# A decoder's six layers as one run of units, with the feed-forward laid into the following group

## What was changed

The six layers become one run of 192 units, without a drain between layers. A step is now numbered by layer `l`, group `g` and place `k` (0 to 7) in the group; the feed-forward of group `g - 1` is laid into steps 3 to 7 of group `g`:

- step 3: a DMA shifts four batches of `x` into `lnz`, and VectorE takes the statistics
- step 4: VectorE normalises, TensorE transposes into bank 0, ScalarE evicts twice
- step 5: all six hidden products in a row: block 0 in banks 0 and 1, block 1 in banks 5 and 6 (those of the weighted values), block 2 in banks 3 and 4 (the scores'); three gelus on ScalarE and three gated products on VectorE
- steps 6 and 7: the product with `W2`, two batches each, in the free half of the bank of the output projection, and the residual

`Wqkv` in its split form, `Wo` and the rotation table are kept twice, for the layer at hand and the next, whose weights are split in step 2 of each group. The bias `b2` becomes one more row of `W2` against a row of ones, so GpSimd's addition of it is gone; so are the matmuls that shifted `x` and the evictions of their result. GpSimd, not VectorE, makes the low part of the transposed input. ScalarE loads the gelu table in step 5 and the other table in step 6 of each group; the exponential of one unit is done a step early so that none falls between. The layers are written out one after the other; inside a layer, group 0 is written out and groups 1 to 3 are a loop.

```diff
+def stream(eng, body):
+    for l in range(LAYERS):
+        for k in range(UPER):
+            body(l, 0, k, lambda lag: l > 0 or k - lag >= 0, l > 0)
+        with eng.Fori(1, GROUPS) as g:
+            for k in range(UPER):
+                body(l, g, k, lambda lag: True, True)
+    for k in range(UPER):
+        body(LAYERS, 0, k, lambda lag: k - lag < 0, True)
...
+        FA, FG = (bank[0], bank[5], bank[3]), (bank[1], bank[6], bank[4])
+        YF = TB_[:, D:3 * D]
...
+            def load_z(ff):
+                b = bass.ds(ff.batch, G)
+                sp.dma_start(lnz[:, :, 0:64], x[:, b, 0:64]).then_inc(ld_z, 16)
+                sp.dma_start(lnz[1:P, :, 64:128], x[0:P - 1, b, 64:128]).then_inc(ld_z, 16)
...
+                if k == 3 and ffn:
+                    sp.wait_ge(u_y, nu(Unit(l, g, -1)))
                     sp.sem_inc(sp_go, 1)
+                    load_z(Ff(l, g))
...
# VectorE
+            def ff_stats(ff):
+                dve.wait_ge(ld_z, ff.n * 32)
+                for j in range(G):
+                    ins = dve.bn_stats(lnstat[:, j, :], lnz[:, j, :])
...
+            def body(l, g, k, live, ffn):
+                if live(0):
...
+                    rotate(at, 0, QKB[at.half], u_sqa, u_adda, u_rota)
+                    dve.wait_ge(u_ssq, nu(at, 1))
+                    square_sums(at, 0)
+                    rotate(at, 1, QKB[1 - at.half], u_sqb, u_addb, u_rotb)
+                    square_sums(at, 1)
+                if k == 4 and ffn:
+                    norm_apply(Ff(l, g).n + LN_FF, zg, ng)
+                if live(2):
+                    weigh(Unit(l, g, k - 2))
+                if live(1):
+                    row_max3(Unit(l, g, k - 1))
+                    less_max3(Unit(l, g, k - 1))
+                if live(3):
+                    if ffn and k >= 6:
+                        residual_wo(Unit(l, g, k - 3), Ff(l, g), k - 6)
+                    else:
+                        residual_wo(Unit(l, g, k - 3))
...
+                if k == 3 and ffn:
+                    ff_stats(Ff(l, g))
+                if k == 5 and ffn:
                     for j in range(FB):
+                        gated(Ff(l, g), j)
...
# ScalarE, end of the body
+                if k == 2 and l + 1 < LAYERS:
+                    split_wq(l + 1, g)
+                if k == 4 and ffn:
+                    take_xfT(Ff(l, g))
+                if k == 5 and ffn:
+                    if live(1):
+                        exps3(Unit(l, g, k - 1))
+                    act.preload_act_table(ACT.Gelu)
+                    for j in range(FB):
+                        gelu(Ff(l, g), j)
...
# TensorE, in the body
+                    if ffn and k == 6:
+                        pe.wait_ge(f_h, ff.n * FB + (1 - FB))
+                    project_qka(at)
+                if live(1):
+                    if ffn and k == 6:
+                        pe.wait_ge(f_h, ff.n * FB)
+                    mask3(Unit(l, g, k - 1))
...
+                if ffn and k >= 6:
...
+                    mm = down(ff, k - 6)
...
+                if ffn and k == 4:
+                    transpose_xf(ff, at if live(0) else None)
+                if ffn and k == 5:
...
+                    pe.wait_ge(f_split, ff.n)
                     if live(0):
+                        pe.wait_ge(u_v, nu(at))
+                        pe.wait_ge(u_rotb, nu(at))
+                    hidden(ff, 0)
+                    if live(2):
+                        pe.wait_ge(u_o, nu(Unit(l, g, k - 2)))
+                    hidden(ff, 1)
                     if live(1):
+                        pe.wait_ge(u_sub, nu(Unit(l, g, k - 1)))
+                    hidden(ff, 2)
```

More of the change, by code:

```diff
@@ L96, with __init__ @@
 class Unit:
-    def __init__(self, i, k):
-        self.u = i * UPER + k
+    def __init__(self, l, g, k):
+        back = isinstance(g, int) and g == 0 and k < 0
+        self.u = g * UPER + (l * UNITS + k)
         self.half = k % HALVES
-        self.batch = i * 2 + k // HALVES
+        self.beta = g * G + (l * B + k // HALVES)
+        self.batch = B + k // HALVES if back else g * G + k // HALVES
         self.bpair = (k // HALVES) % 2
-        self.vwn = i * 2 + k // 2
-def unit_steps(eng, body, tail, between=None):
-    for k in range(UPER):
[L109 to L116, removed]
+        self.layer = l - 1 if back else l
+class Ff:
+    def __init__(self, l, g):
+        back = isinstance(g, int) and g == 0
+        self.n = g + l * GROUPS
+        self.layer = l - 1 if back else l
+        self.batch = B - G if back else g * G - G
+def stream(eng, body):
[5 more added lines that the diff above has]
+                body(l, g, k, lambda lag: True, True)
+    for k in range(UPER):
+        body(LAYERS, 0, k, lambda lag: k - lag < 0, True)
 def build(nc, t, out):
@@ L406, in nb, with nu, nx, nvw @@
                 return at.batch + (CREDIT + 1 - back)
[L408 to L429, removed]
+        def nu(at, back=0):
+            return at.u + (UCREDIT + 1 - back)
+        def nx(at, ahead):
+            return at.beta + (ahead + 1)
+        def nvw(at, back=0):
+            return at.beta * (16 * NVW) + (1 - back) * 16 * NVW
         @block.sync
@@ new lines, in windows @@
+            def windows(at):
+                sp.wait_ge(u_v, nu(at))
+                sp.sem_inc(sp_go, 1)
+                sp.wait_ge(u_o_ps, nu(at, 2))
+                for e in range(2):
+                    for w in range(WINDOWS):
+                        skip = WINDOW if w == 0 else 0
+                        r0 = e * 2 * WINDOW
+                        sp.dma_start(vw[r0 + skip:r0 + 2 * WINDOW, at.half, w, :, :],
+                                     v3[WINDOW * (w - 1) + skip:WINDOW * (w + 1), at.half, e, :, :]
+                                     ).then_inc(ld_vw[at.half], 16)
@@ new lines, in body @@
+            def body(l, g, k, ffn):
+                at = Unit(l, g, k)
+                first = isinstance(g, int) and g == 0
+                last = isinstance(g, int) and g == GROUPS - 1
+                if first and k == 0 and l + 1 < LAYERS:
+                    sp.wait_ge(wq_split, (l + 1) * QUARTERS)
+                    load_wq(l + 1)
+                if k == 3 and ffn:
+                    sp.wait_ge(u_y, nu(Unit(l, g, -1)))
+                    sp.sem_inc(sp_go, 1)
+                    load_z(Ff(l, g))
+                if l == LAYERS:
+                    return
+                if first and k == 4 and l + 1 < LAYERS:
+                    if l > 0:
+                        sp.wait_ge(u_y, nu(Unit(l, g, -1)))
+                    load_wo(l + 1)
+                windows(at)
+                if at.half == 1 and not (last and l == LAYERS - 1 and k >= G):
+                    sp.wait_ge(x3_ps, nx(at, 2))
+                    sp.sem_inc(sp_go, 1)
+                    sp.wait_ge(f_x, (g + l * GROUPS) * 2 + GROUPS)
+                    sp.sem_inc(sp_go, 1)
+                    b = (g + 1) % GROUPS * G if isinstance(g, int) else g * G + G
+                    load_x(b + k // HALVES, at.bpair)
+                if first and k == UPER - 1:
+                    if l + 1 < LAYERS:
+                        sp.wait_ge(w1_split, l + 1)
+                        load_w1(l + 1)
+                    if l > 0:
+                        sp.wait_ge(u_y, nu(Unit(l, g, 4)))
+                        load_w2(l)
@@ L555, in _ @@
+            for b in range(2):
+                load_x(b, b)
+            for b in range(2):
+                sp.wait_ge(x3_ps, b + 1)
+                load_x(b + 2, b)
+            for l in range(LAYERS):
+                for k in range(UPER):
+                    body(l, 0, k, l > 0)
+                with sp.Fori(1, GROUPS - 1) as g:
                     for k in range(UPER):
-                        body(i, k, True)
+                        body(l, g, k, True)
                 for k in range(UPER):
-                    body(OUTER - 1, k, False)
@@ L687, in _, with xT_low, table @@
+            def xT_low(slot, count):
+                pool.wait_ge(x3_hi, count)
+                pool.tensor_tensor(xTl[:, slot, :], xTf[:, slot, :], xTh[:, slot, :].bitcast(F32),
+                                   ALU.subtract).then_inc(x3_done, 1)
+            def table(l):
+                sc = qks_all[:, l, :, :]
                 for c in range(2):
-                    ins = pool.tensor_tensor(rot_tab[:, c, :, :, :],
+                    ins = pool.tensor_tensor(rot_tab[:, l % 2, c, :, :, :],
@@ L711, in _ @@
-                add_b2(GROUPS - 1)
-                split_wq(l + 1, GROUPS - 2)
-                split_wq(l + 1, GROUPS - 1)
+            def body(l, g, k, live, ffn):
+                first = isinstance(g, int)
+                if k == 5 and ffn:
+                    split_xf(Ff(l, g))
+                if live(0):
+                    at = Unit(l, g, k)
+                    add(at, 0, u_rota, u_sca, u_adda)
+                    add(at, 1, u_rotb, u_scb, u_addb)
```

(215 more changed lines are left out.)

699 lines of the change are left out of this document (201 added, 498 removed).

## The program it belongs to

```python
def shift_tokens(t):
    a, s = jnp.split(t, 2, -1)
    s = jnp.pad(s, ((0, 0), (1, 0), (0, 0)))[:, :-1]
    return jnp.concatenate([a, s], -1)

def ffn_layer(x, g, bln, W1, b1, W2, b2):
    mu = x.mean(-1, keepdims=True)
    var = ((x - mu) ** 2).mean(-1, keepdims=True)
    xn = (x - mu) / jnp.sqrt(var + 1e-05) * g + bln
    hg = xn @ W1 + b1
    a, gate = jnp.split(hg, 2, -1)
    return a * jax.nn.gelu(gate, approximate=False) @ W2 + b2

for i in range(DEPTH):      # 6
    x = attn_layer(shift_tokens(x), Wqkv[i], q_scale[i], k_scale[i], Wo[i]) + x   # 16 heads, windows of 32
    x = ffn_layer(shift_tokens(x), ln_g[i], ln_b[i], W1[i], b1[i], W2[i], b2[i]) + x   # inner width 341
```

## Where the time went without the edit

| what | value |
|---|---|
| median of 3 runs | 2331.21 us (2318.84 to 2333.13) |
| the profiled execution's own time | 2330.82 us |
| its span | 2328.8 us |
| TensorE busy | 1971.4 us (85%) |
| VectorE busy | 1581.5 us (68%) |
| ScalarE busy | 1328.0 us (57%) |
| GpSimd busy | 1137.6 us (49%) |
| mean granted TensorE clock | 0.922 |

### Profiler output for the unedited kernel

How to read it: one execution, slowest core, us unless ns; L and a number is a source line. 1 busy time by engine, 2 the same in 40 slices (tenths; PEclk the granted TensorE clock), 3 DMA queues, 4 the chain that set the end, 5 groups by cost and what they waited for, 6 DMA issues and landing times.

```text
span 2328.8 us, 90880 instructions
## 1 busy us (share of the span) xinstructions
PE 1971.4 (85%) x35138; PEld 1567.2 (67%) x35138; DVE 1581.5 (68%) x3036; ACT 1328.0 (57%) x3174; POOL 1137.6 (49%) x1094
## 2 busy tenths in 40 slices
PE   5699996499976899966999769997689996799974
PEld 3588885377754677755777557776567774577753
DVE  4544445678855788765788657886578875578856
ACT  1255554477743677635777446775367772477741
POOL 1111112566633666626666346664266662466632
PEclk7799998699978999988999989998899997799987
DMA  4000000222211222203222122332032320223210
GB/s 144 3 7 4 4 5 0 62 70 71 71 49 32 71 70 70 72 10 81 67 69 70 38 56 69 71 71 58 7 90 70 71 70 16 68 69 71 69 48 21
DMA packets 169605, 124.50 MB, mean 53 GB/s; under 512 B 56169, under 2 KB 166182, under 8 KB 169254
## 3 DMA queue, kind: packets, MB, share of 16 engines
q1 hardware_dynamic: 169510, 123.05, 21.1%
HBM read 25.38 MB, written 1.05 MB: 11 GB/s over the span
## 4 chain that ended last, share of the span: by engine, by line
PE 52%; issue 27%; ACT 8%; POOL 7%; DVE 1%; POOLq 0%; ACTq 0%; DVEq 0%
PE psum L1637 8%; PE psum L1620 6%; PE psum L1596 5%; PE psum L1549 4%; PE psum L1551 4%; PE psum L1550 4%; PE psum L1574 4%; ACT qkT L1220 3%; PE psum L1628 3%; PE psum L1607 2%; PE psum L1498 2%; PE psum L1505 2%; ACT sq L1215 2%; POOL wl L637 2%; POOL ra L657 2%
## 5 line engine op out<-in xcount | busy, mean ns | idle before, releaser
L657 POOL TENSOR_TENSOR ra<-rt 128x512 f32<-128x512 f32 x384 | 492.5, 1283 | 380.1 <-DVE rt L934 380.1
L934 DVE TENSOR_TENSOR rt<-psum,rot_tab 128x1024 f32<-128x1024 f32 x384 | 468.5, 1220 | 264.1 <-ACT sq L1215 263.8
L665 POOL TENSOR_TENSOR qks<-ra,rn 128x512 f32<-128x512 f32 x384 | 392.4, 1043 | 72.9 <-ACT rn L1256 72.9
L1549 PE MATMUL psum<-wh,xTh 128*128 128x512 f32 x576 | 282.2, 490 | 12.9 <-DVE rt L934 6.5
L1226 ACT ACTIVATE oT<-psum 128x512 f32<-128x512 f32 x192 | 114.8, 598 | 275.0 <-PE psum L1628 275.0
L939 DVE TENSOR_REDUCE ssq<-sq 128x8 f32<-128x512 f32 x384 | 259.6, 676 | 0.0
L1215 ACT ACTIVATE sq<-psum 128x512 f32<-128x512 f32 x384 | 229.6, 598 | 31.9 <-PE psum L1551 16.5
L1574 PE MATMUL psum<-ident,qks 128*128 128x128 f32 x1536 | 240.4, 279 | 8.5 <-POOL qks L665 8.5
L1220 ACT ACTIVATE qkT<-psum 128x512 f32<-128x512 f32 x384 | 230.9, 601 | 13.6 <-PE psum L1574 13.2
L1637 PE MATMUL psum<-wo,oT 128*128 128x128 f32 x1536 | 231.6, 296 | 4.1 <-ACT oT L1226 4.1
L1551 PE MATMUL psum<-wh,xTl 128*128 128x512 f32 x576 | 234.1, 406 | 0.0
(11 more groups left out here) (156 smaller groups left out, 3818.2 us busy)
## 6 DMA issues: line engine op xcount, KB each, us to landing
vw<-v SPq DMA_DIRECT2D x1152, 65.0 KB, 2.0
vw<-v SPq DMA_DIRECT2D x384, 32.5 KB, 1.8
wst<-in_L_ffn_Wqkv SPq DMA_DIRECT2D x28, 256.0 KB, 3.4
wst<-in_L_ffn_Wqkv SPq DMA_DIRECT2D x7, 512.0 KB, 5.7
wo<-in_L_ffn_Wo SPq DMA_DIRECT2D x7, 512.0 KB, 3.9
xin<-x SPq DMA_DIRECT2D x108, 32.0 KB
xin<-x SPq DMA_DIRECT2D x108, 31.8 KB
w1st<-in_L_ffn_W SPq DMA_DIRECT2D x7, 341.0 KB, 4.0
```

Of the source, the lines that this page charges most:

```text
L657: pool.tensor_tensor(halves(ra[:, ab, :]), halves(rt[:, ab, 0, :]), halves(rt[:, ab, 1, :])[:, :, ::-1, :], ALU.add).then_inc(add_done, 1)
L665: pool.tensor_tensor(qks[:, ab, :].rearrange("p (g d) -> p g d", d=DH), ra[:, ab, :].rearrange("p (g d) -> p g d", d=DH), rn[:, ab, :].uns ...
L934: dve.tensor_tensor(rt[:, ab, :, :], qk_bank.unsqueeze(1).to_broadcast([P, 2, HW]), rot_tab[:, :, :, :, :].rearrange("p c a h d -> p c (a ...
L1549: pe.matmul(ps, xh, whi, start=True, stop=False)
```

## Expected

TensorE was taken to set the pace in attention: 24 groups at 69.4 us make 1666 us in place of 1877, a gain of 211; 2331 - 211 + 30 = 2150 us, range 2080 to 2235 us.

## On the chip

Change in run time: +5.0%.

The changed kernel takes 2449.53 us (median of 4 runs, 2438.93 to 2457.81) against 2332.17 us: a ratio of 1.0503, with a 95% interval of 1.0430 to 1.0575. It is slower by 5%, where 2150 us was forecast.

A forecast was written before the change was run, and what follows sets the result against it.

The forecast's parts named there:

- a layer loses 86 us around its feed-forward: Between layers' attention units: drain, feed-forward, reload and fill take 86 of 312.9 us a layer, against 34 us of TensorE work.
- the forecast's sum: Per group of the changed kernel: 56.8 + 8.6 = 65.4 us with TensorE full, 69.4 us with estimated stall.
- the 4 us of stall: Estimated addition per group, for VectorE's little air in a unit, normalisation, statistics behind a transfer, and two ScalarE table loads.
- TensorE goes on at 7.1 us a unit: Inside attention TensorE sets the pace, busy 57.22 of 58 us; a unit takes 7.1 us, 56.8 us a group.
- the transfer and the statistics cost part of 4 us a group: In one unit of each group, statistics behind a transfer of four batches were covered by the estimated 4 us stall.
- the feed-forward's other pieces fit: Each group's feed-forward, laid into eight running units, adds 8.6 us of TensorE work, plus a share of 4 us stall.
- the 12.6 us forecast: What each group was expected to lose to its feed-forward laid into running units; the opposing case said some 22 us.
- the 30 us behind them: After the last unit, the last group's feed-forward runs with nothing to hide it: an estimated 30 us back.
- The way to the other side: Engines' fixed orders make the feed-forward chain stop units: some 22 us lost a group, about 2375 us; slower over 1%, 0.03.

## Review

### Why the prediction was wrong

The forecast was 2150 us, a gain of 181 us, and the kernel became 117 us slower (ratio 1.0503, 1.0430 to 1.0575). The main cause is two losses of about the same size that the change brought in, about 300 us together, which ate a gain that is really there: instructions that TensorE had to wait for, and a transfer that VectorE waited for at the head of its queue. With both taken away the changed kernel was 190 us faster than the old one with the same products.

- **That a layer loses 86 us around its feed-forward, against 34 us of TensorE work, and that laying it into running units gives most of that back: right.** With fewer instructions for TensorE (score and value products four times as wide) and without the transfer that shifts four batches for the feed-forward, the changed kernel took 2037.7 us, against 2228.2 us for the old order with the same wide products: 190 us less, where 181 were forecast. That the two figures lie so close is partly chance: the run leaves the shift out altogether, so it shows what the two losses hide and not what a complete kernel would take, and its units are shorter. A group took 64.4 us; with eight units at the 54.2 us that they take with wide products, the forecast's sum would be 62.8 us with TensorE full and 66.8 us with the 4 us of stall.

- **That TensorE goes on at 7.1 us a unit, since it sets the pace there: wrong, the first step that failed.** The 57.22 busy us of 58 held for later passes of a loop over four units. The change writes six layers out and loops over eight units in place of four, and TensorE's program has to be brought in again and again: 289 packets of its instruction queue in place of 83, and 184.5 us in place of 29.8 in which TensorE is idle and only the issue of the next instruction ends it. A group took 80.8 us where 65.4 us and 4 us of stall were forecast. Shown by itself: the old kernel with nothing changed but the form of TensorE's program went from 2336.3 to 2579.3 us, with 287 packets and 196.9 us of such idle time. Shown the other way: with wide products in both kernels no such idle time is left, and the changed kernel went from 5.0% above the old one to 1.0% below it. That these stops are waits for instructions is read from the packets; the profile has no row for the arrival of an instruction. The Trainium skill, "Advanced Engine Details and Errata", section ISA Cache, gives TensorE 128 KB for instructions, in lines of 16 KB or 256 instructions; the packets here are 4.70 MB / 287 = 16.4 KB, which agrees with the size of a line. That a loop of four units is kept and one of eight is not would fit such a limit, but no run here measured it. The Trainium skill, "Runtime: NRT & Kernel Launch", section Instruction fetch mechanics, calls the cost of crossing a 16 KB boundary "mostly hidden"; the trace differs, since 204 packets more cost 243 us, 1.2 us each.

- **That the transfer and the statistics cost part of 4 us a group: the second step that failed, a term far too small.** The forecast priced the statistics and the normalisation by VectorE's busy time and did not price the transfer's way. The shift lands 9.2 us after its second issue, in every group and also in the last, where no other transfer is ahead of it; before that, SyncE has other value transfers to issue (5.17 us for eight in the group shown), and VectorE's fixed order holds the next unit's rotations behind the statistics. VectorE waited 98.7 us for it in 24 groups with TensorE's stops, and 178.4 us, 7.4 us a group, with the stops gone. Without the transfer the changed kernel took 2326.6 us, 123 us less; with the stops gone, leaving it out was worth 168 us (2205.9 to 2037.7 us).

- **That the feed-forward's other pieces fit: right.** Without the two losses the unit with the statistics took 7.06 us. Normalisation and transposes added about 2.8 us to a unit, the hidden products about 4.4 and the two halves of the last product about 1.4 each; with 54.2 us for eight wide units of the old order the whole feed-forward cost 10.2 us a group, under the 12.6 us forecast. TensorE's own work in it is 8.6 us, so 1.6 us are left for bank sharing, gelu table loads and gating together, which no run tells apart. The forecast's sum also counts the last group's feed-forward twice, among the 24 groups and in the 30 us behind them, at most 12.6 us too much.

- **The way to the other side, that the whole feed-forward chain stops the units, was named with 2375 us, and slower by over 1% had 3%.** The outcome lay past it, and for another reason in part: the chain did stop the units, but mainly at its transfer, and the second loss was none of the chain's work. That loss was not among the rivals, although the trace of the old kernel had it in small: all 17 of its stops for issue lie in the first units of a layer or in its drain, where code is run that was not run just before. The first units took up to 11.7 us, those of the later passes of the loop 6.87 and 7.28 us by turns, without a stop.

The two losses overlap, so their sizes depend on which is taken away first: 123 us for the transfer and 181 for the instructions, or 136 for the instructions and 168 for the transfer (each against the old order with the same products).

Not settled: whether the stops come from a loop that is too long to be kept or from instructions used up faster than they arrive; the wide products changed both at once. The packets show that both played a part. A unit of the old order has some 328 matmuls and weight loads in the trace (1312 and 1309 in eight units) and cost 1.4 packets where its code had to be brought in; 192 fewer in each of 192 units should save an estimated 160 of the 289 packets if the loop were still brought in at every pass, and leave about 130 (estimates from these counts). The changed kernel with wide products moved 65, so its loop was kept in the main; and the group that is written out ahead of each loop, whose code is new in every layer, ran without a stop too. No run tried a complete kernel without the two losses, such as a loop over four units for TensorE and the shift by another way than this transfer.

### What to carry to other kernels

A busy share near 100% in a loop says, as it did here, how fast the engine works on instructions that it already has; before a loop is lengthened or written out, count the instructions of a pass and look at what the first pass of each loop costs in the trace. Work laid into a running pipeline should bring no wait to the head of an engine's queue: follow each new transfer from the event that allows its issue, through what the issuing engine does first, to its landing. And when a large structural gain fails to appear, take away the suspected losses one by one and together, since each may hide the other.

### What the runs showed of the hardware

In the run with TensorE's program alone written out, one more packet of instructions cost 1.2 us of time on average (243 us for 204 packets) but 0.8 us of visible idle time (167 us). The rest is in TensorE's busy time, which grew for the same work by 78 us (1971.4 to 2049.5): right behind a stop matmuls are slower. In the changed kernel TensorE was granted its full clock (1.00) in a unit without a stop, and 0.89 on average in the stretch of 15.1 us with a stop of 2.47 us and a wait of 3.11 us; behind that stop a 128x512 matmul took 0.63 us at 2256.08, and 0.39 us at 2258.95. In the run with TensorE's program alone written out, the same shows after a stop of 3.21 us.

Most stops for instructions do not fall between blocks of work: in the changed kernel 65 of 107 (123.0 of 184.5 us) were in the middle of the row of 64 small score products, which take about 1 us together.

A transfer within the core that moves four batches, shifted by one token, in pieces of 256 bytes landed 9.2 us after its second issue, whether value transfers were queued around it or none.
